# A two-batch fused block kernel: a second batch's feed-forward rows woven differently into a causal attention

**Profiler page.** The page is one execution under the profiler, slowest core; times in us unless marked ns, Lnnn a source line. Parts: engine busy times, 40 slices in busy tenths (PEclk is TensorE's granted clock), DMA queues, the critical chain, the costliest instruction groups (busy, mean ns, idle before and its releaser), DMA issues.

```text
span 722.9 us, 13649 instructions
## 1 busy us (share of the span) xinstructions
PE 559.9 (77%) x4082; PEld 400.0 (55%) x4136; DVE 451.9 (63%) x1194; ACT 310.3 (43%) x645; POOL 259.2 (36%) x275
## 2 busy tenths in 40 slices
PE   4857783698599688897845455889999999999980
PEld 3755142353466456474633253567777777777760
DVE  3699599644676398268594767835555556565550
ACT  2666685275744233565504133034343443434330
POOL 2252533110310156336253343314444444545431
PEclk9879557588799989999957855589999999999996
DMA  8600800000000029998972495822222222222324
GB/s 267 218 1 2 117 1 0 1 0 1 0 1 1 0 37 197 136 97 92 142 113 44 52 132 73 146 72 46 42 51 41 48 44 44 44 44 44 44 31 131
DMA packets 48019, 46.99 MB, mean 65 GB/s; under 512 B 6022, under 2 KB 42090, under 8 KB 47947
## 3 DMA queue, kind: packets, MB, share of 16 engines
q0 software_dynamic: 33216, 31.36, 31.9%
q1 hardware_dynamic: 14763, 15.12, 6.4%
HBM read 49.66 MB, written 11.47 MB: 85 GB/s over the span
## 4 chain that ended last, share of the span: by engine, by line
PE 59%; DVE 16%; ACT 8%; issue 5%; DMA 3%; DVEq 3%; POOL 2%; ACTq 1%; SPq 0%; POOLq 0%
PE ps L1771 15%; PE ps L2237 15%; PE ps L2245 8%; PE ps L2247 6%; PE ps L2022 4%; DVE EWS L1325 2%; PE ps L1958 2%; DVE stats L1173 2%; DVE EWS L1327 2%; DVE EWS L1316 1%; DMA EWS<-in_L_ffn_W_dram 1%; PE ps L2221 1%; PE ps L2034 1%; PE ps L1954 1%; ACT EWS L802 1%
## 5 line engine op out<-in xcount | busy, mean ns | idle before, releaser
L2237 PE MATMUL ps<-xT,EWS 128*128 128x128 bf16 x1872 | 158.2, 221 | 4.6 <-DVE xT L1682 3.3
L2237 PEld LDWEIGHTS ps<-xT,EWS 128*128 x1872 | 131.2, 98 | 42.2 <-issue 6.5
L1152 ACT ACTIVATE hid<-ps,expert_b 128x128 f32<-128x128 f32 x312 | 84.9, 383 | 108.1 <-PE ps L2237 108.0
L775 POOL DMA_INDIRECT sum_rows<-rows_out,dst_now x39 | 66.8, 1713 | 116.1 <-DVE src_now L1692 92.1
L2245 PE MATMUL ps<-EWS,hid 128*128 x263 | 99.3, 380 | 2.0 <-DVE hid L1701 1.6
L2247 PE MATMUL ps<-EWS,hid 128*128 x312 | 85.1, 273 | 3.9 <-issue 1.3
L1682 DVE COPY xT<-ps 128x512 bf16<-128x512 bf16 x39 | 16.5, 423 | 75.1 <-PE ps L2221 75.1
L766 POOL DMA_INDIRECT rows_in<-split_rows,src_now x39 | 41.1, 1053 | 33.9 <-DVE src_now L1692 23.2
L1701 DVE TENSOR_TENSOR hid<-hid 128x1024 bf16<-128x1024 f32 x39 | 47.9, 1229 | 3.9 <-issue 1.4
L649 POOL TENSOR_SCALAR EWS<-EWS 128x1024 bf16<-128x1024 f32 x16 | 17.6, 1097 | 83.6 <-ACT EWS L942 75.9
L608 POOL DMA_DIRECT2D EWS<-in_L_ffn_W_dram x32 | 35.6, 1363 | 32.8 <-ACT EWS L802 32.0
(11 more groups left out here) (275 smaller groups left out, 1128.8 us busy)
## 6 DMA issues: line engine op xcount, KB each, us to landing
EWS<-in_L_ffn_W_dram POOLq DMA_DIRECT2D x64, 256.0 KB, 7.7
res<-in_x_dram SPq DMA_DIRECT2D x4, 512.0 KB, 8.9
res<-EWS POOLq DMA_DIRECT2D x4, 512.0 KB, 9.7
acc<-f2b_s POOLq DMA_DIRECT2D x4, 512.0 KB, 7.8
split_rows<-EWS SPq DMA_DIRECT2D x4, 512.0 KB, 5.2
sum_rows<-res SPq DMA_DIRECT2D x4, 512.0 KB, 4.5
EWS<-in_L_ffn_w_dram SPq DMA_DIRECT2D x1, 1024.0 KB, 10.1
stage_in<-in_L_ffn_w_dram SPq DMA_DIRECT2D x1, 1024.0 KB, 12.1
```

Source lines behind the costliest of these rows:

```text
L775: pool.indirect_dma_start(out=sum_rows, out_offset=bass.IndirectOffsetOnAxis(ap=dst_now[:, u:u + 1], axis=0), in_=rows_out[:, u, :], in_of ...
L1152: last = act.activation(hid[:, v, m * P:(m + 1) * P], bank(2 + 2 * v + m // 4)[:, (m % 4) * P:(m % 4 + 1) * P], ACT.Gelu_apprx_tanh, bias= ...
L2237: last = pe.matmul(dst, lhsT, rhs, start=(n == 0), stop=(n == len(terms) - 1))
```

**Timings so far.**

| quantity | before |
|---|---|
| time, median of 3 runs (range) | 724.87 us (723.58 to 726.68) |
| time of the profiled execution | 724.63 us |
| span of the profiled execution | 722.9 us |
| busy: PE, DVE, ACT, POOL | 559.9, 451.9, 310.3, 259.2 us |
| 140 to 150 us: PE busy, granted clock | 8.70 us, 0.50 |
| 180 to 190 us: PE, DVE, ACT busy, granted clock | 1.62, 8.84, 9.65 us, 0.74 |
| 200 to 240 us: granted clock | 1.00 |

**Computes.**

```python
def act_quant_fake(x):
    scale = 127.0 / jnp.clip(jnp.max(jnp.abs(x), axis=-1, keepdims=True), 1e-05)
    return jnp.clip(jnp.round(x * scale), -128.0, 127.0) / scale
...
h = layernorm(x, ln1_g, ln1_b)          # first feed-forward
h = bitlinear(h, w1, b1)                # 256 -> 1024, codes and ternary weights
h = jax.nn.gelu(h, approximate=False)
h = layernorm(h, ln2_g, ln2_b)
h = bitlinear(h, w2, b2)                # 1024 -> 256
...
score = jnp.einsum('bqd,bkd->bqk', Q, K) / jnp.sqrt(jnp.float32(Lk))   # second block, causal
score = score + jnp.triu(jnp.full((Lq, Lk), -jnp.inf), k=1)
att = jax.nn.softmax(score, axis=-1) @ V
```

**Change tried.** Four queues are reordered; no arithmetic changes. TensorE: the transposes of the normalised rows move up by one first product, the four query products alternate with first products and with the preparation of tiles 12 to 15, values 0 to 3 alternate with first products 12 to 15, and tile 8's transposes and second product come ahead of the first score. ScalarE: gelus alternate with the query copies, the squares of tiles 8 to 11 stand together behind the last query copy, and the squares of tiles 12 to 15 stand in attention tiles 0 and 1 behind a `scale_row`. VectorE: `hidden_row` is split into `row_gained` and `row_scales`; attention tile i takes its largest value, gains row 10 + i, does the attended addition and a finish, and then the row's scales, for i from 0 to 5; and the rounding of group 3 moves ahead of the means of tiles 8 to 11. GpSimd takes tiles 8 to 11 before the second reciprocal root.

```diff
--- before.py
+++ after.py
@@ -677,10 +677,10 @@
             c_rsqrt(0, 1)
             a_codes(GB + 1)
             hidden_rstd(TB, G)
-            row_codes(TB)
-            row_codes(TB + 1)
+            for t in range(TB, TB + G):
+                row_codes(t)
             hidden_rstd(TB + G, G)
-            for t in range(TB + 2, NT):
+            for t in range(TB + G, NT):
                 row_codes(t)
 
 
@@ -972,11 +972,9 @@
             copy_qT(GB, 7)
             copy_inverse_of(GB)
             gelu(TB)
+            c_copy_nT(0, 0)
             gelu(TB + 1)
-            c_copy_nT(0, 0)
-            gelu(TB + 2)
             c_copy_nT(0, 1)
-            gelu(TB + 3)
 
 
             def c_copy_qm(b, k):
@@ -1045,37 +1043,37 @@
             NEGATED = (0, 4, 8, 12, 15, 18, EARLY * EBLK)
 
 
-            for k in range(DC * GB):
+            gelu(TB + 2)
+            c_copy_qm(0, 0)
+            gelu(TB + 3)
+            c_copy_qm(0, 1)
+            copy_qT(GB + 1, 7)
+            c_copy_qm(0, 2)
+            copy_inverse_of(GB + 1)
+            c_copy_qm(0, 3)
+            for k in range(G):
                 square(TB + k)
-                c_copy_qm(0, k)
-            for i in range(G):
-                c_copy_vp(0, i)
-            copy_qT(GB + 1, 7)
-            copy_inverse_of(GB + 1)
-            for i in range(G):
-                gelu(TB + G + i)
-                c_copy_vp(0, G + i)
-                if i == 2:
-                    scale_row(TB)
+            for k in range(G):
+                gelu(TB + G + k)
+                c_copy_vp(0, k)
+            c_copy_vp(0, G)
+            c_copy_vp(0, G + 1)
+            scale_row(TB)
+            c_copy_vp(0, G + 2)
+            c_copy_vp(0, G + 3)
+            copy_q2T(TB)
             scale_row(TB + 1)
-            for i in range(G):
-                square(TB + G + i)
-            scale_row(TB + 2)
-
-            c_exponential(0, 0)
-            copy_q2T(TB)
-            c_copy_pT(0, 0)
-            scale_row(TB + 3)
-            for i in range(1, TB):
+
+            for i in range(TB):
                 c_exponential(0, i)
                 c_copy_pT(0, i)
-                if i < TB - 1:
-                    copy_q2T(TB + i)
-                if i in (2, 3):
+                if TB + 1 + i < NT:
+                    copy_q2T(TB + 1 + i)
+                if TB + 2 + i < NT:
                     scale_row(TB + 2 + i)
-                elif i in (5, 6):
-                    scale_row(TB + 1 + i)
-            copy_q2T(NT - 1)
+                if i < 2:
+                    square(TB + G + 2 * i)
+                    square(TB + G + 2 * i + 1)
 
             for b in range(1, B):
                 y = b - 1
@@ -1316,15 +1314,15 @@
                 dve.scalar_tensor_tensor(v2[:, t % 2, :], y2_row(t), neg_mean[:, t:t + 1], ln2_g_s,
                                          ALU.add, ALU.mult)
 
-            def hidden_row(t):
-                if t + 1 < TB:
-                    start_rows(t + 1)
+            def row_gained(t):
                 v = v2[:, t % 2, :]
                 dve.drain()
                 dve.wait_ge(f_rstd, t + 1 if t < TB else TB + 1 + (t - TB) // G)
                 dve.scalar_tensor_tensor(v, v, rstd2[:, t:t + 1], ln2_b_s, ALU.mult, ALU.add)
                 dve.drain()
-                dve.tensor_reduce(vmax[:, t:t + 1], v, X, ALU.max, apply_absolute_value=True)
+
+            def row_scales(t):
+                dve.tensor_reduce(vmax[:, t:t + 1], v2[:, t % 2, :], X, ALU.max, apply_absolute_value=True)
                 dve.drain()
 
                 dve.tensor_scalar(vmax[:, t:t + 1], vmax[:, t:t + 1], 1e-5, 1.0 / 127.0, ALU.max, ALU.mult)
@@ -1335,6 +1333,12 @@
                 dve.drain().then_inc(f_sx, 1)
                 if t + 1 not in (TB, NT):
                     centre(t + 1)
+
+            def hidden_row(t):
+                if t + 1 < TB:
+                    start_rows(t + 1)
+                row_gained(t)
+                row_scales(t)
                 if 2 <= t < TB:
                     finish(t - 2)
 
@@ -1364,9 +1368,10 @@
             c_moments_of(0, 1)
             c_normalise(0, 0)
             c_normalise(0, 1)
-            start_rows(TB, G)
             a_round(3)
             a_inverses(TB + G, G)
+            start_rows(TB, G)
+            dve.drain()
             dve.wait_ge(in_late, 16 * 8)
 
             def c_attended(b, i):
@@ -1381,11 +1386,14 @@
                 dve.tensor_scalar(s2raw[:, b, g, j, :], o[:, D:DV], rowinv[:, i:i + 1], None, ALU.mult
                                   ).then_inc(c_acc, 1)
 
-            def c_tile(b, i):
+            def c_largest(b, i):
                 L = (i + 1) * P
                 dve.wait_ge(c_scores, TB * b + i + 1)
                 dve.tensor_reduce(negmax[:, i:i + 1], ps[:, 0:2, :].rearrange("p a n -> p (a n)")[:, 0:L],
                                   X, ALU.max, negate=True).then_inc(c_max, 1)
+
+            def c_tile(b, i):
+                c_largest(b, i)
                 if i:
                     c_attended(b, i - 1)
 
@@ -1488,18 +1496,19 @@
             hidden_row(TB)
             hidden_row(TB + 1)
             start_rows(TB + G, G)
-            hidden_row(TB + 2)
-            c_tile(0, 0)
-            hidden_row(TB + 3)
-            for i in range(1, TB):
-                c_tile(0, i)
-                finish(TB + i - 1)
-                if i in (2, 3):
-                    hidden_row(TB + 2 + i)
-                elif i in (5, 6):
-                    hidden_row(TB + 1 + i)
+            for i in range(TB):
+                t = TB + 2 + i
+                c_largest(0, i)
+                if t < NT:
+                    row_gained(t)
+                if i:
+                    c_attended(0, i - 1)
+                    finish(TB + i)
+                else:
+                    finish(TB)
+                if t < NT:
+                    row_scales(t)
             c_attended(0, TB - 1)
-            finish(NT - 1)
             dve.drain()
 
             for b in range(1, B):
@@ -1996,13 +2005,16 @@
 
 
 
-            def c_queries(b, g):
+            def c_query(b, g, o):
                 pe.wait_ge(c_nT, GB * b + g + 1)
                 if b and g == 0:
                     pe.wait_ge(c_acc, TB * b)
+                product(bank((4 + DC * g + o) % 5), lambda c: M1[:, c, o * P:(o + 1) * P],
+                        lambda c: nT[:, c, g * 512:(g + 1) * 512]).then_inc(c_qm_psum, 1)
+
+            def c_queries(b, g):
                 for o in range(DC):
-                    product(bank((4 + DC * g + o) % 5), lambda c: M1[:, c, o * P:(o + 1) * P],
-                            lambda c: nT[:, c, g * 512:(g + 1) * 512]).then_inc(c_qm_psum, 1)
+                    c_query(b, g, o)
 
             def c_values(b, i):
 
@@ -2036,8 +2048,8 @@
                 last.then_inc(c_pT_psum, 1)
                 if i + 1 < TB:
                     c_score(b, i + 1)
-                if b == 0 and 0 < i < TB - 1:
-                    transposes(TB + i)
+                if b == 0 and i < TB - 1:
+                    transposes(TB + 1 + i)
                 pe.wait_ge(c_pT, TB * b + i + 1)
                 if i:
                     pe.wait_ge(c_acc, TB * b + i)
@@ -2106,30 +2118,33 @@
             pe.wait_ge(a_qT, GB + 1)
             inverse_transposed(bank16(7), 2, TB, G)
             first_layer(TB)
+            c_transposes(0, 0)
             first_layer(TB + 1)
-            c_transposes(0, 0)
+            c_transposes(0, 1)
             first_layer(TB + 2)
-            c_transposes(0, 1)
+            c_query(0, 0, 0)
             first_layer(TB + 3)
-            c_queries(0, 0)
-            c_queries(0, 1)
-            for i in range(G):
-                c_values(0, i)
+            c_query(0, 0, 1)
             codes_transposed(GB + 1, bank16(7)).then_inc(a_qT_psum, 1)
+            c_query(0, 1, 0)
             pe.wait_ge(a_qT, GB + 2)
             inverse_transposed(bank16(7), 3, TB + G, G)
-            for i in range(G):
-                first_layer(TB + G + i)
-                c_values(0, G + i)
+            c_query(0, 1, 1)
+            for k in range(G):
+                first_layer(TB + G + k)
+                c_values(0, k)
+            c_values(0, G)
+            c_values(0, G + 1)
+            transposes(TB)
+            c_values(0, G + 2)
+            c_values(0, G + 3)
+            second_layer(TB)
             pe.wait_ge(c_vp, TB)
             c_score(0, 0)
-            transposes(TB)
             for i in range(TB):
                 c_tile(0, i)
                 if i < TB - 1:
-                    second_layer(TB + i)
-            transposes(NT - 1)
-            second_layer(NT - 1)
+                    second_layer(TB + 1 + i)
 
             for b in range(1, B):
                 y = b - 1
```

**After the run.** Change in run time: +0.91%.

The changed kernel took 731.64 us (median of seven runs, 728.96 to 733.83) against 724.87 us before: a ratio of 1.0091, 95% interval 1.0061 to 1.012. Run once more later, beside other kernels on one chip, it took 732.95 us against 723.91 us there (1.0127, interval 1.0078 to 1.0175). The profiled execution has a span of 731.7 us (before 722.9 us).

What follows compares the result with a forecast made beforehand. No single engine was taken to bound the kernel, but a chain of waits across TensorE, ScalarE and VectorE. Terms -4, -2, +7 gave about +1 us, plus about 1.5 us for the clock: 727.5 us, 8 in 10 between 720 and 733.

Steps and rivals of the forecast that it cites:

- The first exponential: Start of the attention loop: with four squares of about 1.3 us out of the way, it comes about 4 us earlier.
- The low clock: TensorE, new idle stretches ahead of tile 13 and tile 8's transposes: they may bring the low clock, about 1.5 us added.
- the squares ahead of tile 12's gelu: ScalarE in the opening: the other four squares now delay tile 12's gelu; counted within the net 4 us gain.
- The attention loop's first tiles: First to fourth exponential: about 23 us, 16.0 before, from square pairs of 2.6 us, a root wait and VectorE rows.
- the wait for the root: Attention tile 2: its row waits for the root made from the moved squares; no separate size given.
- A VectorE row per tile: Attention tiles 2 and 3: VectorE has a whole row per tile, gain alone 1.28 us, near 7 us with the rest.
- The end: Behind the last attended product: some 3 us leave the path, less 1 us for the last attended addition, about 2 us shorter.

**Why the prediction was right in direction and short in size.**

I forecast 727.5 us, between 720 and 733, likeliest no change; measured were 731.64 us, 0.9% slower. The time lies in the range, and slower had 38 chances in 100. The likeliest time was short by 4 us. That the time lies in the range owes something to the width of 13 us: the second measurement, 732.95 us, stops just short of its upper end.

**The main cause.** The alternating opening, in which first products take turns with queries and then with values, leaves value products behind the last first product, where the first exponential waits for them, and holes on TensorE ahead of that: 4.45 us behind the four squares of tiles 8 to 11, which all stand ahead of tile 12's gelu, and 2.80 us ahead of tile 8's transposes. Before, those squares ran beside queries and values. ScalarE's timeline of the kernel before (gelus of tiles 8 and 15):

```profile
140.26 1.11 ACT L928 ACTIVATE EWS<-ps,EWS 128x1024 f32<-128x1024 f32 x1 [2.96 <-PE ps L1958]
...
179.15 1.11 ACT L928 ACTIVATE EWS<-ps,EWS 128x1024 f32<-128x1024 f32 x1 [0.17 <-PE ps L1958]
```

The changed kernel (gelu of tile 15, scaling of tile 8, copy of value 6):

```profile
175.08 1.11 ACT L928 ACTIVATE EWS<-ps,EWS 128x1024 f32<-128x1024 f32 x1 [1.06 <-PE ps L1967]
...
178.79 1.23 ACT L942 ACTIVATE EWS<-EWS,plus_magic 128x1024 f32<-128x1024 f32 x1
183.04 0.45 ACT L988 ACTIVATE VP<-ps 128x333 f32<-128x333 f32 x1 [3.02 <-PE ps L1780]
```

The gelu of tile 15 was not late: 38.9 us after that of tile 8 before, 33.7 and 35.9 us in two traces of the changed kernel. But from it to the first exponential took 12.9 and 14.3 us, against 10.4 before, although the four squares of tiles 12 to 15, of 1.3 us each, had left this stretch. Five value products stood in it, where before there was one, and the last two of them stood behind tile 8's transposes, which waited for codes whose scaling stood on ScalarE behind three value copies.

With the value products put into the holes, and the loop left as changed, the kernel took 726.47 us against 732.95 us for the changed kernel beside it, so 6.5 of 9.0 us of loss went. In its trace the way from the gelu of tile 15 to the first exponential is 6.1 us:

```profile
172.66 1.11 ACT L928 ACTIVATE EWS<-ps,EWS 128x1024 f32<-128x1024 f32 x1 [0.17 <-PE ps L1967]
...
178.81 0.37 ACT L995 ACTIVATE EWS<-ps,negmax 128x128 f32<-128x128 f32 x1
```

Tile 8's scaling moved in that kernel too (31.7 us after tile 8's gelu, not 37.4), so how the 6.5 us divide between the value products, this scaling and the low clock was not measured. Put alone into the kernel before, the opening cost 4.5 us and the loop 2.1 us; together that is about the measured 6.8.

**The first exponential, forecast about 4 us earlier: the step that failed.** Its start was 49.3 us after tile 8's gelu before; it was 46.6 us in one trace of the changed kernel (2.8 earlier) and 50.2 us in another (0.9 later). I had named the squares ahead of tile 12's gelu, but took the net gain as 4 us; the value products left behind the last first product, and tile 8's scaling behind their copies, had no term. With the old opening and only the loop changed the first exponential came at 41.4 us, so the new opening ate 5 to 9 us.

**The low clock, forecast at 1.5 us behind the new idle stretches.** It came: behind the hole ahead of tile 13 the four matmuls of a first product took 1.89 us at 164.64 us; at 174.00 us they took 1.04. What it cost there in all was not measured. The clock also differed where I had not looked, in the first products 8 to 11: with the clock at 0.50 until about 151 us the gelu of tile 12 came 25.2 us after that of tile 8, with full clock from about 143 us 21.0 us. These 4 us are a difference between executions and not shown to be a price of the change: the trace of the kernel before has 0.50 from 140 to 150 us as well, and of six traces with the new opening three had the clock up early and three late. Nor did they decide the time: the execution with the clock up early took 733.38 us, the other 731.34 us.

**The attention loop's first tiles, forecast from 16 to about 23 us.** Measured 23.8 and 24.5 us: right. Its parts: with the squares of tiles 12 to 15 cut to 64 columns it took 20.3 us, with those squares back ahead of the loop 17.6 us. In the trace VectorE's row of tile 12 waits for the root made from the squares, 5.46 us. Order on ScalarE and the wait for the root thus made the loop longer. A VectorE row per tile did not pace all of it, but it did pace the last step: from the third to the fourth exponential took 8.0 us in both traces, in which VectorE does the row of tile 12, from 205.30 us in the first, and takes the fourth largest value only behind it. That step was 7.1 us before.

```profile
205.30 1.28 DVE L1321 SCALAR_TENSOR_TENSOR EWS<-EWS 128x1024 f32<-128x1024 f32 x1 [5.46 <-POOL EWS L596]
```

(VectorE's timeline of the changed kernel, the gain of tile 12's row; L596 is GpSimd's root.)

**The end, forecast 2 us shorter.** From the fourth exponential to the next batch's first statistics took 43.7 us before and 41.7 us after: right, and from the start of the last attended product to those statistics 8.0 us before and 5.8 us after (247.61 to 253.43 us). The chain of waits of the kernel before:

```profile
241.28 4.76 PE ps L1771 x16
...
249.26 0.43 DVE stats L1173
```

**Sum in the traces:** -2.8 + 7.8 - 2.0 = +3.0 us with the clock up early, +0.9 + 8.5 - 2.0 = +7.4 us with it up late; the forecast was -4 + 7 - 2 + 1.5 = +2.5. The first of these sums is near the forecast, but its execution lost more behind these steps.

**Left open.** In the first trace of the changed kernel another 4.6 us were lost behind the next batch's first statistics, in unchanged code; in the second none (478.3 and 473.6 us; 473.6 before). Over all eight traces that rest runs from 473.6 to 479.1 us. Which part of that follows from the change was not settled. So the 4.5 us of the opening put alone into the kernel before cannot be read off its trace, where the way from tile 8's gelu to those statistics is 1.4 us longer than before and the rest 5.5 us. Nor was it settled why the loop put alone, whose way to those statistics is 0.6 us shorter in its trace, takes 2.1 us more by median.

**What to carry to other kernels.**

Work that runs free beside a busy engine is not free once it is gathered ahead of something that engine waits for: list what each moved piece stood beside before, not only what it stood ahead of. When a piece is taken out of one wait, look for the hole it makes elsewhere and for independent work to fill it: here the same value products, with a scaling that moved along, were worth 6.5 us in another place. Where an engine's clock can come up at different times in the same program, look at a second trace before a difference of a few microseconds is put down to an order.

**What the hardware showed that I had not expected.**

TensorE's clock came up 8 us apart in two executions of one program: 0.50 until about 142 us in one, until about 150 us in the other. The engine had worked through the same instructions, though not at quite the same times: it had last stood still for long for 4.88 us up to 135.10 us in the first and for 4.05 us up to 133.38 us in the second. The Trainium skill's page "TensorE: Matmul & The Clock Gate", section "What's actually happening", states two levels only, 1.2 and 2.4 GHz. The traces agree: whole windows show 0.50 or 1.00, and others, such as 0.88, only where the clock changed.

VectorE's gain of a row took longer when GpSimd's codes ran at that time. VectorE's timeline of the changed kernel:

```profile
218.64 1.85 DVE L1321 SCALAR_TENSOR_TENSOR EWS<-EWS 128x1024 f32<-128x1024 f32 x1
...
226.01 1.91 DVE L1321 SCALAR_TENSOR_TENSOR EWS<-EWS 128x1024 f32<-128x1024 f32 x1
```

GpSimd's timeline of the same kernel:

```profile
218.37 1.04 POOL L649 TENSOR_SCALAR EWS<-EWS 128x1024 bf16<-128x1024 f32 x1 [6.19 <-ACT EWS L942]
225.80 1.04 POOL L649 TENSOR_SCALAR EWS<-EWS 128x1024 bf16<-128x1024 f32 x1 [6.39 <-ACT EWS L942]
```

GpSimd started first and kept its 1.04 us; VectorE's row, 1.28 us alone at 205.30 us, took 0.57 and 0.63 us more, a little less than GpSimd still had to go (0.77 and 0.83 us). The Trainium skill's page "SBUF — State Buffer", section "SBUF: two separate sides", states that a port pair which the two engines share is an exclusive lock, held for a whole instruction by whichever starts first. These rows agree.
